# Another order of turns in the first node stage of a graph and expert network

### What is the reference?

```python
x = x + _L0_gnn_ref(_layernorm(x), edge_index, W_l, W_r, att, bias)   # softmax over edges, elu, residual
x = x + _L0_ffn_ref(_layernorm(x)[None], Wr, br, W1, b1, W2, b2)[0]   # this stage
x = x + _L1_gnn_ref(_layernorm(x), edge_index, W, b)
x = x + _L1_ffn_ref(_layernorm(x)[None], hash_proj, W1, W2)[0]

# _L0_gnn_ref
w = ea / jnp.maximum(denom[dst], 1e-16)
out = jax.ops.segment_sum(w[:, :, None] * x_l[src], dst, num_segments=n)
return jax.nn.elu(out.reshape(n, H * C) + bias) + x
# _L0_ffn_ref: E = 8, H = 32
topk_logits, topk_idx = jax.lax.top_k(xf @ Wr + br, 1)
for e in range(E):
    h = jax.nn.relu(xf @ W1[e] + b1[e])
    out = out + jnp.where((topk_idx[:, 0] == e)[:, None], gate_k * (h @ W2[e] + b2[e]), 0.0)
```

### Which lines change?

VectorE's list now begins with the two products that feed `oc`; the sum with the experts' product comes third, and `positive` and `negative` stand near the end, each a turn earlier for the same tile. The cast of the expert's number to float32 is gone, and the comparison reads the integer. The three small steps for the next layer's scales come a turn later. GpSimd's `average` and `minus_mean1` have one lag less. TensorE's first product (`up`) has one lag more, and the turn begins with the two products, the transposes behind them. ScalarE does `exp_of` and `spread1` a turn earlier, and copies the turned node row (`copy1`) ahead of the hidden row (`copy_h`).

```diff
 # GpSimd
-tiles_in_turn(NT, ((3, average), (9, pairwise(root1)), (6, pairwise(minus_mean1)), (15, fourwise(minus_mean2)),
+tiles_in_turn(NT, ((2, average), (9, pairwise(root1)), (5, pairwise(minus_mean1)), (15, fourwise(minus_mean2)),
                     (20, fourwise(root2)), (1, later_rows)))
 # VectorE
-                def number_f(t):
-                    h = t % 2
-                    dve.wait_ge(c_i8, t + 1)
-                    nc.vector.tensor_copy(ix[:, h, :], i8[:, h, 0:1]).then_inc(c_ix, 1)
                 def one_hot(t):
...
-                    dve.wait_ge(c_ix, t + 1)
-                    nc.vector.tensor_tensor(hm[:, h, FC:FC + P], iota3[:], ix[:, h, :].to_broadcast([P, P]),
+                    dve.wait_ge(c_i8, t + 1)
+                    nc.vector.tensor_tensor(hm[:, h, FC:FC + P], iota3[:], i8[:, h, 0:1].to_broadcast([P, P]),
                                             ALU.is_equal).then_inc(c_oh, 1)
...
-                    (11, hidden), (5, negative), (0, once(larger, 0)), (21, fourwise(slopes)), (11, best), (2, listed_part),
-                    (0, once(below, 0)), (21, fourwise(shifts)), (11, its_number), (2, self_part),
-                    (0, once(edge_share, 1)), (21, fourwise(shifts_up)), (11, number_f), (4, positive),
-                    (0, once(weight_sum, 1)), (11, one_hot), (0, once(inverse, 1)), (14, add_experts), (11, routed),
-                    (0, once(shares, 1))))
+                    (2, listed_part), (2, self_part), (11, hidden), (0, once(larger, 0)), (14, add_experts), (11, best),
+                    (0, once(below, 0)), (22, fourwise(slopes)), (11, its_number), (0, once(edge_share, 1)),
+                    (22, fourwise(shifts)), (22, fourwise(shifts_up)), (11, one_hot), (3, positive),
+                    (0, once(weight_sum, 1)), (4, negative), (0, once(inverse, 1)), (11, routed), (0, once(shares, 1))))
 # TensorE
-                tiles_in_turn(NT, ((8, turn1), (9, up), (12, turn_h), (13, down)))
+                tiles_in_turn(NT, ((10, up), (13, down), (8, turn1), (12, turn_h)))
 # ScalarE
-                tiles_in_turn(NT, ((4, exp_of), (8, spread1), (0, exp_group), (12, copy_h), (19, spread2), (8, copy1),
+                tiles_in_turn(NT, ((3, exp_of), (7, spread1), (0, exp_group), (8, copy1), (12, copy_h), (19, spread2),
                                    (25, scaled)))
```

More of the change, by code:

```diff
@@ L974, in gnn_ffn @@
         i8 = sb("i8", [P, 2, 8], U32, pc)
-        ix = sb("ix", [P, 2, 1], F32, pc)
         hm = sb("hm", [P, 2, FC + P], F32, pc)
@@ L984, in gnn_ffn @@
         (c_mn, c_df, c_f, c_s, c_den, c_rd, c_w, c_ta, c_ts, c_o, c_ex, c_xq, c_x1, c_nm, c_sq, c_ve, c_rs,
-         c_tr1, c_x1T, c_up, c_hb, c_m8, c_i8, c_ix, c_oh, c_hm, c_trh, c_hT, c_dn, c_x2, c_nm2, c_sq2, c_ve2, c_rs2,
+         c_tr1, c_x1T, c_up, c_hb, c_m8, c_i8, c_oh, c_hm, c_trh, c_hT, c_dn, c_x2, c_nm2, c_sq2, c_ve2, c_rs2,
          c_sc, c_gs, c_b2) = (
-            sem("c_" + n) for n in ("mn df f s den rd w ta ts o ex xq x1 nm sq ve rs tr1 x1T up hb m8 i8 ix oh hm "
+            sem("c_" + n) for n in ("mn df f s den rd w ta ts o ex xq x1 nm sq ve rs tr1 x1T up hb m8 i8 oh hm "
                                     "trh hT dn x2 nm2 sq2 ve2 rs2 sc gs b2").split())
```

### Where does the old version spend its time?

How to read it: one execution, slowest core, us unless ns; L and a number is a source line. 1 busy time by engine, 2 the same in 40 slices (tenths; PEclk the granted TensorE clock), 3 DMA queues, 4 the chain that set the end, 5 groups by cost and what they waited for, 6 DMA issues and landing times. The chain is left out here.

```text
span 2897.4 us, 43557 instructions
## 1 busy us (share of the span) xinstructions
PE 2210.0 (76%) x11528; PEld 1299.3 (45%) x11554; DVE 1832.6 (63%) x5185; ACT 920.1 (32%) x2016; POOL 1780.9 (61%) x2144
## 2 busy tenths in 40 slices
PE   8999999947776737999978859999997577775000
PEld 3444444425555525666644425666664344443000
DVE  5777767524444539999951115777778477675766
ACT  1111111124454514677773314555554000000000
POOL 4555555566666428888636634777776555554776
PEclk9999999968899968999989979999998699898555
DMA  6655555458888736788749956666773699997999
GB/s 203 223 186 189 188 182 182 166 167 248 271 255 252 226 127 199 241 263 263 237 175 330 357 199 232 214 215 217 217 215 104 186 353 380 345 327 244 353 355 368
DMA packets 361541, 699.30 MB, mean 241 GB/s; under 512 B 51513, under 2 KB 85139, under 8 KB 361297
## 3 DMA queue, kind: packets, MB, share of 16 engines
q1 hardware_dynamic: 239816, 399.95, 40.4%
q0 software_dynamic: 76720, 218.39, 24.5%
q10 hardware_dynamic: 44761, 78.17, 7.5%
HBM read 426.08 MB, written 287.44 MB: 246 GB/s over the span
## 5 line engine op out<-in xcount | busy, mean ns | idle before, releaser
L2079 POOL DMA_INDIRECT xg<-n_rows,ids x219 | 219.2, 1001 | 156.2 <-PE psum L154 84.3
L148 PE MATMUL psum<-wl,xT 128*128 128x512 f32 x632 | 288.8, 600 | 0.0
L148 PE MATMUL psum<-wg,yT 128*128 128x512 f32 x632 | 286.2, 596 | 0.0
L148 PE MATMUL psum<-wr,xT 128*128 128x512 f32 x632 | 284.1, 592 | 0.0
L337 ACT ACTIVATE xb<-xa,xsc 128x512 f32<-128x512 f32 x79 | 64.2, 814 | 480.2 <-POOL xsc L397 480.1
L2251 POOL DMA_INDIRECT q<-slot_outputs,qs x158 | 168.6, 1067 | 74.4 <-issue 47.6
L1654 POOL DMA_INDIRECT slot_tokens<-sl x158 | 167.0, 1057 | 70.7 <-issue 66.6
L154 PE MATMUL psum<-ident,xg 128*128 128x128 f32 x876 | 149.9, 303 | 77.7 <-issue 43.7
L384 POOL TENSOR_TENSOR ve<-mv,epst 128x1 f32<-128x1 f32 x79 | 51.1, 646 | 254.6 <-DVE mv L439 254.6
L684 POOL DMA_INDIRECT gl<-xl_rows,idx x118 | 130.3, 1105 | 112.0 <-DVE vv L736 65.7
L2194 DVE COPY gT<-psum 128x512 f32<-128x512 f32 x219 | 141.9, 683 | 87.9 <-PE psum L154 66.2
(11 more groups left out here) (322 smaller groups left out, 5433.3 us busy)
## 6 DMA issues: line engine op xcount, KB each, us to landing
slot_outputs<-yo ACTq DMA_DIRECT2D x54, 1024.0 KB
x_rows<-x SPq DMA_DIRECT2D x158, 256.0 KB
edge_sums<-eo SPq DMA_DIRECT2D x29, 1056.0 KB
edge_sums<-go SPq DMA_DIRECT2D x29, 1024.0 KB
xT<-in_xTt SPq DMA_DIRECT2D x79, 256.0 KB
xl_rows<-xl SPq DMA_DIRECT2D x79, 256.0 KB
xr_rows<-xr SPq DMA_DIRECT2D x79, 256.0 KB
residual_rows<-xb SPq DMA_DIRECT2D x79, 256.0 KB
```

The costliest lines, as they stand in the source:

```text
L148: last = nc.tensor.matmul(ps, lhs[:, k, :], rhs[:, k, :], start=(k == 0), stop=(k == DK - 1))
L2079: pool.indirect_dma_start(xg[:, t % 8, :], None, XN3, bass.IndirectOffsetOnAxis(ids[:, t:t + 1], 0), bounds_check=NP - 1, oob_is_err=False ...
```

### How long did it take before?

| what | value |
|---|---|
| median of the runs | 2893.44 us |
| the profiled execution's own time | 2899.06 us |
| its span | 2897.4 us |
| granted clock of TensorE, mean over the span | 0.892 |
| VectorE busy over the whole span | 1832.6 us (63%) |
| TensorE busy over the whole span | 2210.0 us (76%) |
| first and last start of GpSimd's sum `oc` (L1059) | 1079.7 and 1456.9 us |
| `oc` (L1059), 79 times | 1268 / 1856 / 2075 ns shortest, median, longest |
| idle of VectorE before the expert sum (L1260) in the stage | 13.8 us, of it 12.7 behind ScalarE's scaled rows |

### Did it help?

The edit cost 0.95% of the run time.

The kernel after the change takes 2921.77 us (median of 9 runs, 2912.46 to 2934.57) against 2894.31 us for the kernel before (10 runs). The ratio is 1.0095, with a 95% interval of 1.0076 to 1.0114: about 27 us slower, where 21 us faster had been forecast. The stage's first product ta begins at 1081.7 us in the trace after and at 1078.2 in the trace before, its last product hm at 1522.9 and 1494.1: of 28.8 us some 25 are made between these two points of the changed stage. (The profiled executions themselves differ by less, 2918.63 against 2899.06 us: what follows the stage was some 9 us shorter in the profile after.) In its middle (tiles 10 to 70, from start to start of hb) a tile takes 5.33 us; it took 5.02.

A forecast was written before the change was run, and what follows sets the result against it. VectorE was taken as the bound: 4.98 - 0.45 - 0.08 + 0.20 = 4.65 us a tile, meeting TensorE's 4.67, taken as 4.71 with waits. Saving 0.27 us over 79 tiles, 21 us, gave 2872 us, range 2858 to 2890.

The forecast's parts named there:

- VectorE is the bound, TensorE close behind: Middle of the changed stage: VectorE has no idle time, 4.98 us a tile; TensorE needs 4.67 us a tile.
- hm is held until GpSimd's sum is done, and the new order frees it, 0.45 us a tile: VectorE's last product of a turn waits for GpSimd's sum oc; freeing it removes about 0.45 us a tile.
- In the new order oc is over before hm starts, which removes the held time: Over 3 us of VectorE work separates oc's two input products from hm, so oc (1.3 to 1.9 us) ends first.
- Three dependent steps next to each other cost 0.2 us a tile: VectorE's maximum, its index and the one-hot now follow directly, without overlap; estimated cost 0.2 us a tile.
- The cast gives 0.08 us: VectorE's cast of 0.14 us half hides behind its neighbours; dropping it saves some 0.08 us a tile.
- It ends slower if the experts' sum waits for ScalarE's scaled rows: VectorE's expert sum waits 0.7 us each time for ScalarE's scaled copy: 5.35 us a tile, 2922 us; chance of slower 0.07.
- The forecast's sum: VectorE's time a tile in the changed stage: 4.98 - 0.45 - 0.08 + 0.20 = 4.65 us.

### Why was the prediction wrong?

**Main cause.** VectorE sets the time of this stage, and the change did not end the time that it stands held by GpSimd: it moved it to other instructions. The last product of a turn (hm), held until then while GpSimd added the two products (its sum oc), became free (median 0.883 to 0.417 us, 0.49 us a tile). In its place a maximum of 32 values (mxn) came to stand right behind the start of that sum, and takes 2.018 us at the median where it took 0.179 (0.44 us a tile); the one-hot is held in 14 of 79 turns (0.16 us a tile). Together that is 0.60 us a tile against 0.49. With the sum on GpSimd cut to half its columns (the other half left out) and all of VectorE's instructions as they are, the kernel took 2874.6 us, ratio 0.9962 and not 1.0095, and a tile 4.84 us and not 5.33. The sum was then 0.55 us shorter, and it no longer started late: over 0.9 us behind its inputs in none of the tiles 10 to 69, where the changed kernel has 25 such tiles.

The moved hold is why nothing was gained. That the kernel became slower has a second part: of the 0.39 us by which a tile grew, the hold makes 0.11 (0.60 less 0.49), the index search now right behind the MAX8 that it needs and ahead of the one-hot that needs it 0.20, the small steps of the scales and shares 0.11 and all else 0.02, less 0.06 for the cast. As an estimate from the same figures, 5.38 - 0.60 = 4.78 us a tile would be left without the moved hold, below the 4.99 of before.

**Step by step.**

- "VectorE is the bound, TensorE close behind": right. With TensorE's order and the order of ScalarE's copies put back alone the time was 2918.05 us. With ScalarE's small exponential last it was 2917.69 us, though TensorE's 29.5 us of waits for ScalarE's rows had become 1.9. In the first of the two VectorE lost 7.4 us less in the one-hot and stood idle 7.4 us longer before the experts' sum: two changes that cancel.
- "hm is held until GpSimd's sum is done, and the new order frees it, 0.45 us a tile": right in mechanism and size (0.49).
- "In the new order oc is over before hm starts, which removes the held time": this is the step that failed. The sum oc is over and hm is free, but the forecast put the time held at nothing for whatever would stand beside oc instead, and there it measured 0.60 us a tile. It looked only at the one instruction that was held before. What has to be asked is what stands in the 1.3 us after the start of the sum in the new order. Of the instructions there the hidden row (hb) and the experts' sum read one tensor from SBUF and pass, while the maximum reads two and is held. The trace of the kernel before had both kinds in it: the experts' sum beside oc at 0.67 us, hm held.
- Left unsaid, but counted on, was that GpSimd's sum follows its two products directly. GpSimd has its other steps and an indirect DMA in hand, so that in 25 of the tiles 10 to 69 (12 before the change) the sum starts about 1 us late. The held time then reaches as far as the one-hot, and whatever is moved away is followed by the next. With the maximum alone at the head of the turn the kernel took 2906.6 us (ratio 1.0056), and a difference of 32 values was held for 1.35 us; with the differences moved away too it took 2902.53 us (ratio 1.0060), and a step of 4 values took 0.854 us.
- "Three dependent steps next to each other cost 0.2 us a tile": right for the maximum of eight and its index, 0.20 us. Not counted were the steps of the scales and the shares, which also follow what they need directly, 0.11 us a tile, part of it again held time (with the sum at half its columns the first of the scales' steps took 0.12 us from start to start, for 0.35).
- "The cast gives 0.08 us": 0.06. The comparison with the integer costs nothing that can be seen: 0.278 us at its shortest against 0.274.
- "It ends slower if the experts' sum waits for ScalarE's scaled rows": it did not. Such waits stand only at the end of the stage, behind 1468 us of the trace before and 1523 of the trace after: 12.7 us in all, then 4.4. (VectorE's whole idle time before the experts' sum went from 13.8 to 17.9 us, in the trace after all of it behind 1490 us.) That this case had been given 2922 us, and 2921.77 were measured, is a coincidence.

The forecast's sum came to 4.65 us a tile for VectorE. With what was measured it is 4.99 - 0.49 - 0.06 + 0.20, and then + 0.44 + 0.16 of held time, + 0.11 of small steps and + 0.02 of all else: 5.37, and 5.38 without rounding.

**What stays open.** The maximum's record begins 0.68 us ahead of oc's, while the record of an indirect DMA of GpSimd runs (1290.04 to 1291.47), and does not end before oc does. The DMA alone does not hold such instructions: in the stage, over the eight traces of this case, 988 VectorE instructions with two SBUF inputs began inside the record of an indirect DMA that the sum did not follow within 0.06 us, 620 of them in its last 0.75 us, and none took over 0.07 us more than the shortest of its kind.

Of the 144 that began in the last 0.75 us of a DMA with the sum right behind it, 61 were held, and each of their records ends 0.03 to 0.56 us behind the sum's. Those that began before the second product (ts) was done, or up to 0.15 us behind its end, were free (61 of 61); those from 0.15 to 0.50 us behind it were held (40 of 40). With ts the sum mostly has what it waits for, so the sum seems to count as first from there on; that is an inference. But of the 43 that came later still only 21 were held; 21 of the 22 free ones are one-hots in the old order, such as the one at 1291.96 in the kernel before, 0.28 us long. What decides there is open.

Nor was it tried to leave the sum where it starts on time, or to put independent work back between MAX8, index and one-hot in the new order.

### What carries over to other kernels?

Where VectorE and GpSimd both read SBUF, list for each order of VectorE's work which instructions fall into the time of GpSimd's long ones, and sort them by the number of inputs that they take from SBUF: here those with one (the other in PSUM) passed, and those with two were held, however small they were. An instruction of 4 values a partition (0.854 us in the mean with maximum and differences moved away) cost as much there as a larger one, since it pays what is left of the other engine's instruction. A duration far above its own shortest, with no idle time beside it, is the sign; and moving one victim away gives back little where the next one steps into its place (some 11 us, where the maximum had cost 0.44 us a tile or 35 us), while halving the instruction that holds them gave 38. Moving that instruction was not tried.

### What was not expected of the hardware?

- The held time of a small instruction is the other engine's: 32 values a partition took 0.177 us alone, 1.13 us when issued 0.18 us behind oc's start (1121.99 in the trace after), 2.02 us when issued ahead of a late oc, and 0.594 us at the median with oc halved. The record ends 0.05 to 0.06 us behind oc in each of these held turns.
- The holding goes both ways. In the kernel before oc has a median of 1.856 us, in the kernel after 1.276: there VectorE's product xq, with two SBUF inputs, was already running when oc was issued, as at 1296.98 for 0.67 us with oc at 1297.07 for 1.93. The Trainium skill, page "SBUF — State Buffer", section "SBUF: two separate sides", has the pair of ports go to whichever starts first, for the whole instruction; those two rows agree, 0.09 us apart in their starts and 0.58 us of overlap, while oc is 0.66 us over its shortest. The maximum at 1290.83 does not agree by the start of its record, which is 0.68 us ahead of oc's.
- Not every instruction of GpSimd holds. Its small steps of 1 to 4 values a partition have records of 0.2 to 1.5 us; 1498 VectorE instructions with two SBUF inputs began inside one of them in the eight traces of this stage, and none took over 0.08 us more than the shortest of its kind. So the difference at 1293.46 in the kernel after took 0.17 us beside a step from 1293.15 to 1293.86.
- An index search right behind the MAX8 that it needs, with the one-hot behind it, takes 0.20 us a tile more than the same instructions with independent work in between.
